# Products that nobody reads, put on TensorE between the self-attention and the experts

## What was changed

A helper issues a number of 128x128 products of the identity with itself into a PSUM bank that holds nothing needed at that time. It is called with 10 products between the last logits and the counts, with 28 between the counts and the products that invert the order, and with 24 ahead of the first turn of the experts. Nothing waits on these products but TensorE's own order.

```diff
+def keep_busy(nc, res, bank, count):
+
+
+    for _ in range(count):
+        nc.tensor.matmul(bank[:, 0:P], res.ident[:], res.ident[:], start=True, stop=True)
+
+
 def pairs_in_order(order, step):
...
                 pairs_in_order(SELF_ORDER["tensor"], step)
 
+                pe.wait_ge(s_exp, PAIRS_OF_TILES)
+                keep_busy(nc, res, score_ps[0], 10)
                 pe.wait_ge(s_both, 1)
...
                 mm.then_inc(s_counts, 1)
+                keep_busy(nc, res, score_ps[0], 28)
                 for i in range(ITEMS):
...
                 pe.wait_ge(res.moe_loaded, 16)
+                keep_busy(nc, res, h_ps[0], 24)
                 for j in range(2):
                     turned(j)
```

## The program it belongs to

```python
def _L1_attn_ref(x):
    scores = jnp.einsum('bld,bmd->blm', x, x)
    scores = jax.nn.softmax(scores, axis=1)
    return jnp.einsum('blm,bmd->bld', scores, x)

def _L1_ffn_ref(x, gate_w, w1, w2):
    gate_probs = jax.nn.softmax(jnp.einsum('bnd,de->bne', x, gate_w), axis=-1)
    top_k_probs, top_k_idx = jax.lax.top_k(gate_probs, 2)
    top_k_weights = top_k_probs / jnp.sum(top_k_probs, axis=-1, keepdims=True)
    comb = jnp.sum(jax.nn.one_hot(top_k_idx, 8, dtype=x.dtype) * top_k_weights[..., None], axis=2)
    h = jax.nn.gelu(jnp.einsum('bnd,edf->benf', x, w1))
    expert_out = jnp.einsum('benf,efd->bend', h, w2)
    return jnp.einsum('bne,bend->bnd', comb, expert_out)
...
    x = x + _L1_attn_ref(_layernorm(x, axis=-1))
    x = x + _L1_ffn_ref(_layernorm(x, axis=-1), L1_ffn_gate_w, L1_ffn_w1, L1_ffn_w2)
```

## Baseline

| what | us |
|---|---|
| time, median of 3 runs (1888.01 to 1889.9) | 1888.19 |
| the profiled execution: its own time | 1887.44 |
| the profiled execution: its span | 1885.7 |
| TensorE busy (share of the span) | 1719.3 (91%) |
| VectorE busy (share of the span) | 1014.2 (54%) |
| mean granted clock of TensorE, 1 being full | 0.952 |

### One profiled run, no edit

One profiled execution on the slowest core, in us unless ns is written; L12 is line 12 of the kernel. 1 busy time (PEld: TensorE's weight loads), 2 busy tenths in 40 slices (PEclk: granted clock), 3 DMA queues, 4 the chain that ended last, 5 costly groups with the idle time before them and its releaser, 6 DMA issues. The chain is left out here.

```text
span 1885.7 us, 43732 instructions
## 1 busy us (share of the span) xinstructions
PE 1719.3 (91%) x17640; PEld 1284.5 (68%) x17640; DVE 1014.2 (54%) x2712; ACT 555.4 (29%) x1332; POOL 320.6 (17%) x372
## 2 busy tenths in 40 slices
PE   4999999679999669999999996999999667999997
PEld 2766767479998545555555553677777457999997
DVE  3666666556665437676676764666666562111110
ACT  2555555334443200000000001555555331111111
POOL 1010010045655020000000001101010011333332
PEclk9999999879999879999999997999999876999999
DMA  3110101320000010000000000101016024666662
GB/s 111 29 31 24 36 25 37 107 76 3 3 3 4 6 29 1 1 1 1 1 1 1 1 1 22 35 24 35 24 36 191 11 84 132 184 178 181 178 182 63
DMA packets 55700, 98.58 MB, mean 52 GB/s; under 512 B 7760, under 2 KB 32720, under 8 KB 55504
## 3 DMA queue, kind: packets, MB, share of 16 engines
q1 hardware_dynamic: 47824, 86.36, 14.7%
q0 software_dynamic: 7680, 9.45, 3.2%
HBM read 87.40 MB, written 9.44 MB: 51 GB/s over the span
## 5 line engine op out<-in xcount | busy, mean ns | idle before, releaser
L1154 PE MATMUL switch_m_ps<-switch_held_wqkv,switch_xnT 128*128 128x384 f32 x1024 | 362.0, 490 | 0.0
L1154 PEld LDWEIGHTS switch_m_ps<-switch_held_wqkv,switch_xnT 128*128 128x128 f32 x1024 | 189.0, 192 | 133.4 <-issue 44.1
L1307 DVE SCALAR_TENSOR_TENSOR switch_qkv<-switch_m_ps,switch_route,switch_qkv 128x384 f32<-128x384 f32 x240 | 148.2, 617 | 113.8 <-PE switch_m_ps L1154 112.8
L1789 PEld LDWEIGHTS moe_h_ps<-moe_xsT,moe_w 128*128 128x128 f32 x1280 | 151.4, 194 | 2.0
L1789 PE MATMUL moe_h_ps<-moe_xsT,moe_w 128*128 128x128 f32 x1280 | 151.5, 278 | 0.0
L385 PE MATMUL x_turn_ps<-res_ident,x_probs 128*128 128x128 f32 x1024 | 142.7, 275 | 4.5 <-DVE x_probsT L523 2.4
L1799 PE MATMUL moe_y_ps<-moe_held_w,moe_hiddenT 128*128 x640 | 144.6, 379 | 0.0
L1353 DVE SCALAR_TENSOR_TENSOR res_x<-switch_o_ps,switch_route,res_x 128x256 f32<-128x256 f32 x256 | 123.8, 484 | 33.5 <-PE switch_o_ps L1193 26.3
L385 PEld LDWEIGHTS x_turn_ps<-res_ident,x_probs 128*128 128x128 f32 x1024 | 118.1, 141 | 32.3 <-issue 19.8
L357 PE MATMUL x_stage_ps<-x_ctxT,x_weights_wk 128*128 128x512 f32 x256 | 130.8, 635 | 7.7 <-ACT x_queries L433 3.1
L1193 PE MATMUL switch_o_ps<-switch_held_wo,switch_headT 128*128 128x512 f32 x256 | 130.4, 603 | 0.5 <-ACT switch_headT L1226 0.4
(11 more groups left out here) (265 smaller groups left out, 2504.3 us busy)
## 6 DMA issues: line engine op xcount, KB each, us to landing
moe_w<-in_L_ffn_w SPq DMA_DIRECT2D x40, 1024.0 KB, 6.0
x_ctxT<-in_ctx_T SPq DMA_DIRECT2D x32, 512.0 KB, 3.8
moe_held_w<-in_L_ffn_w SPq DMA_DIRECT2D x1, 8192.0 KB, 28.9
res_x<-in_x SPq DMA_DIRECT2D x2, 1024.0 KB, 6.8
switch_held_wo<-in_L_ffn_o_proj SPq DMA_DIRECT2D x1, 2048.0 KB, 17.8
out<-res_x SPq DMA_DIRECT2D x8, 256.0 KB, 2.5
rows<-self_normed SPq DMA_DIRECT2D x8, 256.0 KB, 2.2
moe_xs<-rows,moe_held_source POOLq DMA_INDIRECT x40, 5.3
```

The source lines that it names most:

```text
L1154: mm = nc.tensor.matmul(m_ps[e % M_BANKS][:, 0:3 * FFN_HEAD], xnT[:, u, k, :], wqkv[:, e, k, :], start=k == 0, stop=k == KC - 1)
L1307: ins = nc.vector.scalar_tensor_tensor(qkv[u % 2][:, :], product, weight, qkv[u % 2][:, :], ALU.mult, ALU.add)
L1789: mm = nc.tensor.matmul(h_ps[n][:, f * P:(f + 1) * P], w1[j % EXPERT_WEIGHTS][:, k, at:at + P], xsT[j % 2][:, k, :], start=k == 0, stop=k ...
```

## Measured

| | median, us | runs | lowest to highest |
|---|---|---|---|
| before, timed beside the change | 1889.41 | 7 | 1886.48 to 1890.16 |
| with the change | 1882.04 | 7 | 1879.95 to 1883.66 |

What follows compares the result with a forecast made beforehand. One chain from VectorE's selection to the first turn, with TensorE at half clock, was taken as the bound. Gains of 5.5 (inversion), 1.5 (counts) and 2.2 us (experts), less 1.2 delay, gave 8.0 us: 1880.2 us, between 1874.5 and 1886.0.

Steps and rivals of the forecast that it cites:

- What bounds the stretch: Between logits and experts, one chain from VectorE's selection to the first turn sets the end; TensorE works there at half clock.
- The inversion, the step that failed: TensorE's products inverting the token order: from 13.94 to about 7 us at full clock, 5.5 us of gain counted.
- The counts: TensorE's counting products after VectorE's selection: from 7.8 to 3.9 us at full clock, only 1.5 us of gain counted.
- The experts: First 64 records of the experts: from 9.64 to 7.46 us at full clock; 2.2 us of gain counted.
- The delay by fills that outlast their waits: Added products in TensorE's waits on the chain: running past those waits was to cost 1.2 us.
- The other side: Fills leave TensorE's clock at half; 28 and 24 products overrun by 1.6 and 3.2 us, ending at 1893.0 us; slower: 0.08.

## Looking back

### Why the prediction was right in its time, and wrong in its largest term

The main cause of the outcome is TensorE's clock in two stretches. The counts, TensorE's products that count the tokens ahead of each one, ran at full instead of half clock (granted clock 1.00 instead of 0.50), which shortened their stage from 8.02 to 4.35 us. The first products of the experts began at full instead of half clock, and the stage from the inverted order to the third turn (a turn transposes one tile's gathered rows) went from 20.06 to 17.53 us. With the first 10 products alone the kernel took 1884.01 us against 1888.40 (5.1 us faster by the ratio, 3.2 to 7.0), with the last 24 alone 1886.15 us (1.9 us, 0.0 to 3.8), and with those two but not the middle 28 it had a ratio of 0.9966, as good as the whole change's 0.9964.

- **What bounds the stretch.** The prediction said that one chain from VectorE's choice to the first turn sets the end, with TensorE at half clock in it. That held: the 6.2 us that the stages of this chain lost came out of the span. It was 7.3 us shorter in the profiled executions, of which 0.84 us lie ahead of the change and 0.3 us behind it and are not its doing.
- **The sum.** 8.0 us were forecast and 6.8 us (4.7 to 9.1) came, but not from the terms that carried the forecast. In its terms the profiled execution gave nothing at the inversion, 3.67 us at the counts, 2.53 us at the experts and no delay, 6.2 us in all. The 5.5 us too many at the inversion were in part made up by 2.2 us too few at the counts, 0.3 us at the experts and 1.2 us of a delay that did not come, so the closeness of the total is luck.
- **The inversion, the step that failed.** The inversion, 32 products that invert the order of the tokens, was to fall from 13.94 to about 7 us at full clock, and 5.5 of these 7 us were counted. It gave nothing: 13.94 us before and after, at a granted clock of 0.50. The prediction had the mechanism, as a doubt: should the counts run fast, 28 products at full clock leave 3 us idle ahead of the inversion, in which the clock may fall again. They left 3.25 us, and it fell after about 2.6 of them. With fast counts the length of that gap could be read off beforehand: 28 x 0.233 = 6.5 us of fill in a wait of 9.5 us. With 40 products in that place the wait shrank to 0.57 us, the inversion took 7.37 us at full clock, and the kernel 1877.08 us.
- **The counts.** They were given 1.5 of 3.9 us, since the first 10 products might end before the clock rose. They gave 3.67. The doubt was not idle: the clock rose only near the end of the first fill, whose mean was 0.55 in this execution, which leaves some 0.4 of its 4.32 us at full, and 0.55 to 0.60 in the three others that were profiled.
- **The experts.** 2.2 us were forecast for their first products at full clock, 2.53 came; with the last 24 products alone, 2.57.
- **The delay by fills that outlast their waits.** 1.2 us were forecast, none came. The third fill did end after the first gather had landed, but the experts' products also need the second turn, and its weight load still waited 0.82 us for the second gather. Little was to spare: VectorE's copy of the first turn, which the second turn needs too, ended about 0.1 us before that load began.
- **The other side.** That the fills would leave the clock at half and only overrun, at 1893 us, did not happen: it rose in the first and in the third fill of every profiled execution that had them.

The Trainium skill, "TensorE: Matmul & The Clock Gate", section "What's actually happening", puts it that "the default state is throttled, and activity releases the throttle". The trace agrees in part: the granted clock went from 0.50 to 1.00 within the first and the third fill and was back at 0.50 after an idle stretch. It differs in the inversion, where 13.94 us of unbroken work at 0.50 released nothing, and the measurement decides.

The Trainium skill, "TensorE: Matmul & The Clock Gate", section "HAM oscillation — how this bites in real kernels", describes bursts of products that each start at the low clock after a wait for DMA. The first 64 records of the experts before the change, 9.64 us, started so, at 0.50 after a wait of 8.32 us for the gather; but here the clock had already been at 0.50 in the inversion ahead of that wait.

### What to carry to other kernels

In this kernel, products that nobody reads were worth the clock that they handed to the real work right behind them, and only where they nearly reached up to it: 10 ahead of the counts gave 3.67 us, 28 that ended 3.25 us too soon gave nothing, and 40 in the same place, 0.57 us short of it, took the inversion from 13.94 to 7.37 us. Size a fill by its length at full clock against the wait that it fills, and count again after each change, since an earlier fill that works makes the next one run faster and so end sooner. An overrun was cheap where the work behind it waited for something else as well.

### What the runs showed of the hardware that was not expected

The same products kept the clock with which they began. The inversion's 64 records of 80 columns ran without a break for 13.94 us at 0.50 when they began at half clock, in all five such executions, and for 7.37 us at 1.00 in the one where they began at full. So the 6.6 us between the two depend on what TensorE did just before.

The clock fell in short waits. It was at full for about 2.6 us of the 3.25 us wait behind the 28 products, for about 2.1 us of the 9.60 us wait behind the counts when only the first 10 products were added (mean 0.61), and for about 1.6 us of the 1.94 us wait behind the fast inversion, with 40 products in the middle (mean 0.91); it stayed full through a wait of 0.57 us ahead of that inversion.
